# Projection matmuls of a graph attention layer: nine in each k step in place of twelve

**Trace summary.** One profiled execution on the slowest core, in us unless ns is written; L12 is line 12 of the kernel. 1 busy time (PEld: TensorE's weight loads), 2 busy tenths in 40 slices (PEclk: granted clock), 3 DMA queues, 4 the chain that ended last, 5 costly groups with the idle time before them and its releaser, 6 DMA issues.

```text
span 703.3 us, 8582 instructions
## 1 busy us (share of the span) xinstructions
PE 446.3 (63%) x3888; PEld 164.9 (23%) x3888; DVE 96.8 (14%) x239; ACT 53.0 (8%) x127; POOL 3.9 (1%) x10
## 2 busy tenths in 40 slices
PE   5999978991466655555456656565455556665466
PEld 2556644230112111121112111121112111211111
DVE  8805734100000000000000000000000000000000
ACT  3123411000000000000000000000000000000001
POOL 2000000000000000000000000000000000000000
PEclk9999996996777777777677777787787767778799
DMA  9999999999999999999999999999999999999996
GB/s 342 438 416 433 431 425 428 431 446 432 437 429 430 429 447 432 421 447 430 429 436 440 425 432 432 440 425 436 432 444 429 425 447 429 429 436 440 410 414 255
DMA packets 9549, 299.06 MB, mean 425 GB/s; under 512 B 1443, under 2 KB 1635, under 8 KB 2100
## 3 DMA queue, kind: packets, MB, share of 16 engines
q1 hardware_dynamic: 8976, 298.49, 98.8%
q10 hardware_dynamic: 518, 0.19, 0.1%
q0 software_dynamic: 32, 0.04, 0.0%
HBM read 298.32 MB, written 0.39 MB: 425 GB/s over the span
## 4 chain that ended last, share of the span: by engine, by line
DMA 58%; PE 37%; DVE 3%; issue 1%; ACT 0%; DVEq 0%
DMA ring<-in_w 53%; PE bank L1059 19%; PE bank L831 9%; DMA ring<-in_w_end 4%; PE bank L1021 3%; PE bank L1045 3%; DMA x_s<-in_x 1%; PE bank L958 1%; PE bank L843 1%; PE bank L850 0%; PE bank L947 0%; DVE stat L507 0%; DVE smx L636 0%; DVE ring L638 0%; DVE ring L646 0%
## 5 line engine op out<-in xcount | busy, mean ns | idle before, releaser
L1021 PE MATMUL bank<-ring,xT 128*32 128x512 f32 x1024 | 142.8, 719 | 104.9 <-DMA ring<-in_w 104.5
L1059 PE MATMUL bank<-ring,qk 128*32 128x512 f32 x960 | 136.0, 718 | 104.8 <-DMA ring<-in_w 104.0
L1021 PEld LDWEIGHTS bank<-ring,xT 128*32 128x32 f32 x1024 | 34.9, 129 | 211.2 <-DMA ring<-in_w 116.5
L1059 PEld LDWEIGHTS bank<-ring,qk 128*32 128x32 f32 x960 | 34.9, 129 | 193.4 <-issue 191.2
L831 PE MATMUL bank<-ring,qk 128*32 128x256 f32 x576 | 42.4, 380 | 0.8 <-DVE qk L660 0.7
L834 PE MATMUL bank<-ring,qk 128*32 128x256 f32 x192 | 42.4, 380 | 0.0
L1045 PE MATMUL bank<-x_s,sc 128*96 128x512 f32 x62 | 34.6, 640 | 12.2 <-DVE x_s L798 11.4
L787 DVE COPY qk<-bank 128x512 f32<-128x512 f32 x14 | 9.7, 692 | 236.5 <-PE bank L1033 236.5
L798 DVE COPY x_s<-bank 128x512 f32<-128x512 f32 x14 | 9.7, 692 | 225.1 <-PE bank L1059 225.1
L831 PE MATMUL bank<-ring,xT 128*32 128x256 f32 x432 | 34.7, 400 | 0.6 <-ACT xT L398 0.6
L468 ACT ACTIVATE qk<-bank 128x512 f32<-128x512 f32 x16 | 9.6, 597 | 336.3 <-PE bank L1021 336.3
(11 more groups left out here) (190 smaller groups left out, 180.9 us busy)
## 6 DMA issues: line engine op xcount, KB each, us to landing
ring<-in_w SPq DMA_DIRECT2D x8, 4096.0 KB, 24.7
ring<-in_gnn_w SPq DMA_DIRECT2D x6, 2048.0 KB, 29.6
ring<-in_gnn_w SPq DMA_DIRECT2D x3, 4096.0 KB, 29.8
ring<-in_w SPq DMA_DIRECT2D x4, 2048.0 KB, 19.6
ring<-in_gnn_w SPq DMA_DIRECT2D x4, 1024.0 KB, 10.5
ring<-in_w SPq DMA_DIRECT2D x4, 1024.0 KB, 21.3
ring<-in_w_end SPq DMA_DIRECT2D x3, 1024.0 KB, 26.9
ring<-in_w_end SPq DMA_DIRECT2D x2, 512.0 KB, 26.5
```

What stands on the lines that cost most here:

```text
L1021: last = mm(ps_h[SLOTS * j:SLOTS * (j + 1), :], xg[:, k, :], w[:, HALF * j:HALF * (j + 1)], start=(k == 0), stop=(k == W1C - 1))
L1059: last = mm(ps_y[d][SLOTS * j:SLOTS * (j + 1), :], h_T[:, P * c + SLOTS * j:P * c + SLOTS * (j + 1)], w[:, j, :], start=(c == 0), stop=(c ...
```

**Starting point.**

- median of 3 runs: 705.74 us (705.38 to 705.95)
- the profiled execution, its time and its span: 705.11 us, 703.3 us
- TensorE matmuls, busy: 446.3 us (63%), 3888 instructions
- VectorE, ScalarE busy: 96.8 us, 53.0 us
- moved by DMA: 299.06 MB, mean 425 GB/s
- share of the chain that ended last: DMA 58%, PE 37%, DVE 3%
- TensorE busy from 20 to 60 us: 40.00 us of 40
- granted clock, 0 to 100 us and 140 to 160 us: 1.00

**Reference program.**

```python
q = x @ wq.T + bq;  k = x @ wk.T + bk;  v = x @ wv.T + bv
q2 = (q @ wiq.T + biq)...;  k2 = (k @ wik.T + bik)...;  v2 = (v @ wiv.T + biv)...
scores = einsum('hnd,hmd->hnm', q2, k2) * scale + mask[None]
out = softmax(scores) @ v2            # per head, then joined to 96 x 1024
x = x + (out @ wo.T + bo)
...
for e in range(8):                    # experts: 1024 -> 4096 -> 1024
    h = relu(x @ w1[e].T);  out = out + combine[..., e, None] * (h @ w2[e].T)
```

**Change tried.** In each k step the three token tiles are multiplied with weight columns 0 to 511 in one matmul each, and with columns 512 to 767 in one each, in place of three matmuls of 256 columns each. The fourth column tile keeps its three matmuls of 256 columns: two now follow the 512-column matmuls, one follows the 256-column ones. The places of all results in PSUM are the same. The bank start flag is raised at k = 0 by the 512-column matmuls, by the first and the third matmul of the fourth tile, and by those of the second bank.

```diff
-                        for q in range(THIRDS):
-                            out = a[:, 256 * q:256 * (q + 1)] if q < 2 else b[:, 0:256]
-                            first = k == 0 and q != 1
+                        stop = k == KT - 1
+                        for out, lo, hi, groups in ((a, 0, HALF, (0, 1)), (b, HALF, WIDE, (2,))):
                             for j in range(TOKENS):
-                                mm(out[T32 * j:T32 * (j + 1), :], actT[:, k, T32 * j:T32 * (j + 1)],
-                                   w[:, kk, 256 * q:256 * (q + 1)], start=first, stop=(k == KT - 1),
-                                   skip_group_check=True)
-                            last = mm(out[N:P, :], actT[:, k, T32 * q:T32 * (q + 1)], w[:, kk, WIDE:D],
-                                      start=first, stop=(k == KT - 1), skip_group_check=True)
+                                mm(out[T32 * j:T32 * (j + 1), 0:hi - lo], actT[:, k, T32 * j:T32 * (j + 1)], w[:, kk, lo:hi],
+                                   start=(k == 0), stop=stop, skip_group_check=True)
+                            for q in groups:
+                                last = mm(out[N:P, 256 * (q % 2):256 * (q % 2) + 256], actT[:, k, T32 * q:T32 * (q + 1)],
+                                          w[:, kk, WIDE:D], start=(k == 0 and q != 1), stop=stop, skip_group_check=True)
```

**After the run.** Change in run time: -0.24%.

The changed kernel takes 703.65 us (median of 9 runs, 703.50 to 703.98), the kernel before 705.44 us in the same comparison (9 runs, 704.95 to 706.05). The ratio is 0.9976, with a 95% interval of 0.9967 to 0.9984: 1.8 us or 0.24% faster. The other 0.4 us of the medians is not in the profiles: the execution profiled before the change took 705.11 us, 0.3 us under its median.

The account below looks back on a forecast made before the run. The prediction took transfers, chiefly the weight queue, to bound the kernel; TensorE's projections stayed at 74 us and the sum for the end was zero (same bytes, order, queue), giving 705.7 us, range 704.6 to 706.9.

Parts of the forecast that it names:

- The transfers bound the kernel: Where the change acts, all 16 DMA engines are busy in every slice; the weight queue holds 98.8% of their time.
- Wider matmuls buy TensorE nothing: In the projections, four 256-column matmuls step every 0.221 us, four 512-column ones every 0.441 us: no time gained.
- the 0.221 us of the prediction: Projections before the change: predicted step of a group of four 256-column matmuls, from 188 fourth-tile matmuls covering 41.5 us.
- its 74 us: Projections, TensorE time before and after: 56 k steps, two passes, 0.66 us each.
- Same bytes, same order, same queue, so the sum is zero: At the kernel's end: the weight transfers stay as they were, so the end moves by zero.
- The range, 704.6 to 706.9 us, and 0.08 for faster: Whole kernel: range around the 705.7 us forecast; 0.08 is the chance of faster by over 0.2%.
- Requests stand some 24 us ahead, which hides small shifts: Weight queue: a 2 MB move lands 29.6 us after issue, moves in about 5 us; slot-release shifts stay hidden.
- The rival, two matmuls in a row in one tile that leave the others empty, and 710 us: Projections grow by 25 us (0.221 us each pass), kernel about 710 us; slower by over 0.2% had chance 0.09.

**Why the prediction was wrong.**

The cause of the 1.8 us, stated outright: the change takes 672 instructions out of TensorE's program, three packets of its code are no longer fetched, and one of them was the 17th, which had made each later landing of weights 1.08 us later. The code comes through the same DMA engines as the weights. Each packet puts one engine 1.5 us behind, by the count of late engines eight of the 16 take them in turn, and a move has landed when its last engine is done. The time steps with the number of packets ahead of the last weights: 14, 16 and 16 of them give 703.8, 703.7 and 703.9 us (changed kernel with the fourth tile multiplied at k = 0 alone, changed kernel, kernel before with the same cut), 17 and 19 give 705.1 and 705.4 us (changed kernel with 336 idle instructions put back, kernel before). The run with 336 idle instructions decides it: its matmuls and its k step are those of the changed kernel, it is level with it up to 658.08 us, and after its 17th packet at 674.5 us its last weights land 1.4 us later. With 672 idle instructions put back (19 packets) the kernel took 705.57 us, but that time came from pauses of the weights. What the sum leaves: 0.3 us of the 1.4 us between the traces was there before the 17th packet, at 193.7 us, and no run explains it; the executions of the kernel before spread by more than that (704.95 to 706.05 us).

The Trainium skill, "Runtime: NRT & Kernel Launch", section "Instruction fetch mechanics", says that an engine's code is refilled in blocks of 16 KiB, 256 instructions, through a DMA queue of the sequencer's own. The trace agrees: the packets are of 16,384 bytes, and 672 instructions fewer (2.6 blocks) took three away. The same section of the Trainium skill calls the cost of a block boundary mostly hidden. For TensorE that holds here: it was busy 40.00 of the 40 us from 20 to 60 us, with five packets in them. On the side of the DMA engines it does not: while the weight queue is full, each block puts one engine 1.5 us behind.

Point by point:

- *The transfers bound the kernel.* Right. The chain spends 63% of the span on DMA, 58% before, and the weight queue holds 98.9% of the engines' time.
- *Wider matmuls buy TensorE nothing.* Right. The k step is 1.29 us with either width, and the kernel with narrow matmuls and a shorter program took 703.91 us. A group of four narrow matmuls thus steps every 0.215 us (1.29 us over six); the 0.221 us of the prediction is busy time over a count, 3% too long, and so is its 74 us. No conclusion hung on it.
- *Same bytes, same order, same queue, so the sum is zero.* This is the step that failed. The bytes of the weights were the same, those of the code were not, and they share the engines. The page before had the line of the code queue, 19 packets with a share of 0.2%, and the prediction passed over it. An average over 16 engines hides its price: on the one engine that ends last, a single packet was worth 1.1 us, 0.15% of the kernel.
- *The range, 704.6 to 706.9 us, and 0.08 for faster.* Too narrow on the side of faster, as it held no term for the program's length.
- *Requests stand some 24 us ahead, which hides small shifts.* Wrong in size, though it did not decide the result. In the run with 672 instructions put back TensorE fell up to 7 us behind, and the weights paused by 2.2 us on the first engine. Time from issue to landing is the length of the queue at that moment and not its slack; that the slots came free too late to keep it filled is the reading that fits, and no run varied it alone.
- *The rival, two matmuls in a row in one tile that leave the others empty, and 710 us.* It did not happen: the k step kept its 1.29 us.

**What to carry to other kernels.**

In a kernel that streams weights all the time, count the packets of code too, and compare engines one by one: a move lands with its latest engine, so 16 KB of code on an engine near the end of the order shows (1.1 and 1.4 us of its 1.5 us here), and on an early one not at all. Fewer instructions can thus win a microsecond where no engine's work changed, and the win comes in steps, so an edit that is worth nothing by its work can measure as faster or slower by 0.2%. Before such a difference is put down to the edit's idea, put instructions that do nothing back and time it; a few in each step, since too many hold the engine up and starve the queue. Count the packets in the trace as well, since a time that matches can have another cause.

**What was not expected of the hardware.**

- The engines' lags persist. The kernel before is 4.18 us from first to last engine at 193.5 us and at 309.6 us, and 5.25 to 5.28 us from 330 to 669 us; nothing evens it out while the queue is full. When the queue ran dry in one run, the lag fell from 4.73 to 0.61 us.
- A packet of code takes 0.97 to 1.23 us before and after the change, most of them 1.02 to 1.10 us, and puts its engine back by more than that, 1.4 to 1.6 us. Why it costs more than its own length is not shown.
- The packets of code go round eight of the 16 engines. This is read from how many engines are late; the traces don't name the engine of a packet.
- Sequencer instructions that wait for nothing, put ahead of the 18 matmuls and 18 weight loads of a k step of 1.29 us, are free at 6 in a step, cost 0.11 us a step at 12, and make the step 2.66 us at 24. One takes 0.106 us where 336 of them stand in a row, and 12 and 24 times that are 1.27 and 2.54 us: with 0.12 to 0.13 us for all the rest (an estimate from these three runs) this gives the 1.40 and the 2.66 us. The kernel before had 48 instructions in a step, all matmuls and weight loads, and passed them in 1.29 us, so 12 waits cost more than the 12 instructions that they stood in for.
